# Language-model tower on one core: second mean from a column of wo's row sums, output projection and first gate products by halves, variance on ScalarE, two loads in two parts

## The chip, the cores and the metric

The kernel runs on one core of a Trainium2 chip. Five engines work side by side, each with its own queue of instructions in program order: TensorE (PE; its weight loads are PEld), VectorE (DVE), ScalarE (ACT), GpSimd (POOL) and SyncE (SP), which here issues nearly all DMAs. They meet only at semaphores. The metric is the device time of one execution in microseconds (us). Three runs of the kernel before gave 147.09, 147.24 and 147.28; the median is 147.24.

## The reference, cut to what matters

There are 2048 tokens, but only 128 different ids, and nothing in the model mixes positions other than through attention, in which each id counts as often as it occurs. So the kernel works on the 128 rows of the vocabulary, and spreads the result to the 2048 tokens at the end.

```
h  = rms(rms(emb[ids]) @ proj.T)                        # 128 different rows of 512
x1 = (h - mean(h)) / sqrt(var(h) + 1e-5)
q, k, v = split(x1 @ w_qkv.T + b_qkv)                    # w_qkv 1536 x 512
h2 = h + softmax(q k.T / sqrt(512)) @ v @ w_out.T + b_out
x2 = (h2 - mean(h2)) / sqrt(var(h2) + 1e-5)
routing = softmax(x2 @ gate_w.T + gate_b) + expert_bias  # 8 experts, the two largest kept
out = h2 + sum_e comb_e * (silu(x2 @ Wg_e.T) * (x2 @ Wu_e.T)) @ Wd_e.T   # 8 x 1408 x 512, 8 x 512 x 704
```

## The kernel before, in words

**Precision.** The large products run in the type fp32r, three times each: every fp32 operand is split in a high part (a copy that rounds, on ACT) and a low part (raw minus high, on DVE), and PE adds hi*hi, hi*lo and lo*hi. So each weight that arrives costs ACT one copy and DVE one subtraction before PE can use it. Small products (output projection, scores, attention) run in plain fp32, which shows as two matmul records per product.

**Staging.** Weights land by DMA in four raw slots and are split into three slots (`slot_hi`, `slot_lo`). wv, wq and wk use raw slots 1 to 3 first. The expert weights are 24 units: 16 gate/up units (unit u, 4 chunks of 704 columns; `split_hi(u, k)` L330, `split_lo(u, k)` L446) and 8 down units. A raw slot is loaded anew when both splits of what it holds are done, and a split slot is written anew when PE is done with it.

**Stages.** From 0 to about 11 us: embedding, first projection, first mean. From 11.5 to 22 us: `project(part)` (L739) for v, q, k, each of 12 matmuls of 512 columns: x hi*w hi, x lo*w hi, x hi*w lo. ACT scales each result (`qkv_scaled`, L359), PE turns it (`turn_part`) and DVE adds a bias. Then the output projection is put ahead of the attention product: vo = v @ wo (`value_out(n, c)`, L764, in two column halves n of 256, four chunks c), scores, exponential, turn of the probabilities, and two attention products probT @ vo[:, half] (L791, L794), with two one-column products of the row sums of vo (`vo_sum`, written by ACT's accumulator at L390), from which the mean of h2 comes early. DVE makes h2 by halves (`attended_half`, L601), the centred x2 by halves (`centred_half`, L606), and the variance (bn_stats, bn_aggr, L621 to L623), from which POOL makes k2, the inverse deviation. The scale k2 is applied only behind the gate products (to the logits at L632 and in silu at L343). PE turns the halves of x2, ACT and DVE split them (`turned_hi_half`, `turned_lo_half`), and `first_gate_up_sum` (L805) takes unit 0 with the router's eight columns beside it. The router (L629 to L656) picks two experts per row on DVE, with one exponential on ACT (L410), after which ACT loads the table of the silu (L414). From unit 1 on, `gate_up_chunk(u, c)` runs 24 matmuls of 352 columns for each unit.

**Order.** All order is written out by hand in each engine's queue; nothing reorders it. ACT's queue from the attention on is, before: the copy of vo half 0 and half 1 (L399, L400), split_hi(1, 0), split_hi(1, 1), high part of x2 turned, half 0 and half 1 (L403, L404), split_hi(1, 2), (1, 3), (2, 0), (2, 1), exponential of the router (L410), silu table (L414), silu(0) (L343), split_hi(2, 2), (2, 3), high part of h2, four splits of unit 3, silu(1). DVE's inter(1) follows silu(1), and behind it stands the first subtraction of unit 3 (L465), for which PE's unit 3 waits.

Of the kernel before, what the change touches and what calls it, by code (L numbers as in the profile page):

```python
# [36 lines left out]
def tower_program(nc, ids, embT, cols, rows, projT, wqkvT, woT, gate_up, down_left, down_right, out):  # L37
# [29 lines left out]
    with ExitStack() as ctx:  # L67
# [14 lines left out]
        wo = sb("wo", [P, DC, D])  # L82
# [58 lines left out]
        vo = sb("vo", [P, D])  # L141
# [12 lines left out]
        def st(i, n=1):  # L154
# [4 lines left out]
        bn2, mv2, u3, k2, lmax, lsum, linv = st(20, 6), st(26, 2), st(28), st(29), st(30), st(31), st(32)  # L159
        spare, bn_halves = st(34, 2), st(36, 12)  # L160
        hb_sum, hb_mean, h2_mean, vo_sum, rinv_d = st(48, 2), st(50), st(52), st(54, 2), st(56)
# [9 lines left out]
        vo_bank = [ps_gu[:, 3, 0:D // 2], ps_acc[:, 0:D // 2]]  # L171
        ps_h = [ps_x[:, 0:HW], ps_acc[:, 0:HW]]
        sumsq_wide, sumsq, scores = ps_gu[:, 3, 0:P], ps_gu[:, 3, 0:1], ps_t[:, 1, 0:P]
        weight_sum, attn_sum = ps_t[:, 1, P:P + 1], ps_gu[:, 2, 0:1]
# [18 lines left out]
        wv_in, wq_in, wk_in, wo_in = (sem(n) for n in ("wv_in", "wq_in", "wk_in", "wo_in"))  # L193
# [22 lines left out]
        hb_meaned, attn_summed, h2_meaned = sem("hb_meaned"), sem("attn_summed"), sem("h2_meaned")  # L216
        h2_ready, moments2, k2_ready, x2_ready, x2_turned, x2T_hi_ready, x2T_lo_ready = (
            sem(n) for n in ("h2_ready", "moments2", "k2_ready", "x2_ready", "x2_turned",
                             "x2T_hi_ready", "x2T_lo_ready"))
# [38 lines left out]
        def _(sp):  # L258
# [11 lines left out]
            for u in range(UNITS):  # L270
# [10 lines left out]
                if u >= RAW:  # L281
                    sp.wait_ge(hi_done, DC * (u - RAW + 1))
                    sp.wait_ge(lo_done, lo_count(u - RAW, DC - 1))
                n_cols = UNIT if u < GATES else CHUNKS * OUT_COLS[(u - GATES) // PAIRS]
# [16 lines left out]
        def _(pool):  # L301
# [16 lines left out]
            pool.wait_ge(moments2, 2)  # L318
            pool.tensor_scalar(u3, mv2[:, 1:2], LN_EPS, 1.0, ALU.add, ALU.mult).then_inc(moments2, 1)
            pool.wait_ge(moments2, 3)  # L320
            pool.tensor_tensor(k2, u3, exponent[:, 0:1], ALU.pow).then_inc(k2_ready, 1)

# [3 lines left out]
        def _(act):  # L326
# [3 lines left out]
            def split_hi(u, k):  # L330
                if k == 0:
                    act.wait_ge(raw_in[u % RAW], 16 * (u // RAW + 1))
                    split_slot_free(act, u)
# [20 lines left out]
            def qkv_hi(part, landed, chunks):  # L354
                act.wait_ge(landed, 16)
                for c in chunks:
                    act.activation(wqkv_hi[part][:, c], (wv, wq, wk)[part][:, c], ACT.Copy).then_inc(wqkv_hi_done, 1)  # L357
# [9 lines left out]
            qkv_hi(0, wv_in, range(3))  # L367
            def turned_hi_half(dst, n, source, ready):
                act.wait_ge(source, n + 1)
# [3 lines left out]
            turned_hi_half(x1T_hi, 0, x1_turned, x1T_hi_ready)  # L373
            turned_hi_half(x1T_hi, 1, x1_turned, x1T_hi_ready)
            qkv_hi(0, wv_in, range(3, DC))
# [3 lines left out]
            qkv_scaled(0)  # L379
            qkv_scaled(1)  # L380
            act.activation(gate_part(slot_hi, 0)[:, :, 0, HALF:], gate_w, ACT.Copy).then_inc(gate_split, 1)
# [6 lines left out]
            def vo_half(n):  # L388
                act.wait_ge(vo_done, n + 1)
                act.activation(vo[:, half_cols[n]], vo_bank[n], ACT.Copy,  # L390
                               accum_out=vo_sum[:, n:n + 1]).then_inc(vo_ready, 1)

            split_hi(0, 0)
            split_hi(0, 1)
            split_hi(0, 2)
            act.wait_ge(softmax_step, 1)
            act.activation(prob[:], scores, ACT.Exp, bias=nmax).then_inc(exp_ready, 1)
            split_hi(0, 3)
            vo_half(0)  # L399
            vo_half(1)  # L400
            split_hi(1, 0)
            split_hi(1, 1)
            turned_hi_half(x2T_hi, 0, x2_turned, x2T_hi_ready)  # L403
            turned_hi_half(x2T_hi, 1, x2_turned, x2T_hi_ready)  # L404
# [40 lines left out]
        def _(dve):  # L445
            def split_lo(u, k):  # L446
                if k == 0:
                    dve.wait_ge(raw_in[u % RAW], 16 * (u // RAW + 1))
                    split_slot_free(dve, u)
                dve.wait_ge(hi_done, DC * u + k + 1)  # L450
# [8 lines left out]
            def split_lo_two(u, k):  # L459
                if k == 0:  # L460
                    dve.wait_ge(raw_in[u % RAW], 16 * (u // RAW + 1))
                    split_slot_free(dve, u)
# [57 lines left out]
            dve.tensor_scalar(k_bias, cols_sb[:, BQKV + 2 * DC:BQKV + 3 * DC], SCALE, None, ALU.mult).then_inc(k_bias_ready, 1)  # L520
            for n in range(2):
# [12 lines left out]
            def qkv_lo(part, landed, chunks):  # L534
                dve.wait_ge(landed, 16)
                for c in chunks:
                    dve.wait_ge(wqkv_hi_done, part * DC + c + 2)
                    dve.tensor_tensor(wqkv_lo[part][:, c:c + 2], (wv, wq, wk)[part][:, c:c + 2],
                                      wqkv_hi[part][:, c:c + 2].bitcast(F32), ALU.subtract).then_inc(wqkv_lo_done, 2)

# [6 lines left out]
            def turned_lo_half(lo, hi, n, hi_ready, ready):  # L547
# [410 lines left out]
```

## Time and profile before

| what | value |
|---|---|
| median of three runs | 147.24 us |
| the profiled execution's own time | 146.54 us |
| its span | 144.9 us |
| PE busy | 136.6 us, 94% |
| weight loads busy | 127.6 us, 88% |
| DVE busy | 121.6 us, 84% |
| ACT busy | 102.3 us, 71% |
| DMA, mean over the span | 309 GB/s, 44.76 MB |
| chain that ended last | PE 80%, ACT 10%, issue 3%, DVE 2% |

The profiled execution is 0.7 us faster than the median of the runs; the 1.6 us between its time and its span lie around the recorded instructions. The granted TensorE clock is full in all 40 slices. Matmul ends are modelled and overlap the next start, so a difference of two starts is the better measure of a matmul than its duration.

### The profile page before, as it was taken

The page shows a single profiled execution, that of the slowest core. Times are in us where ns is not written, and L with a number is a line of the kernel's source. Part 1 is how long each engine was busy: PE and PEld are TensorE (multiplying, and loading weights), DVE is VectorE, ACT ScalarE, POOL GpSimd, SP SyncE. Part 2 cuts the span into 40 slices and gives each one's busy share as a digit, 9 for nine tenths or more (in the row PEclk, how much of TensorE's full clock was granted, in tenths as well). Part 3 has the DMA queues.
Part 4 walks back from the last instruction along what each step waited for, and adds up shares of the span by engine and source line. Part 5 has one row for each costly group of instructions (what it writes and reads, how often), then busy time and mean ns, then how long its engine had stood idle before and what let it go on. Part 6 is the DMA issues. An engine that isn't in the chain of part 4 may idle for free.

```text
span 144.9 us, 2530 instructions
## 1 busy us (share of the span) xinstructions
PE 136.6 (94%) x913; PEld 127.6 (88%) x913; DVE 121.6 (84%) x187; ACT 102.3 (71%) x177; POOL 3.4 (2%) x14
## 2 busy tenths in 40 slices
PE   7999999999997999999999999999999999999760
PEld 2977786779997999999999999999999999999650
DVE  2969995889979999999999999999999999722260
ACT  3249728669999987789998889886976788222340
POOL 2000400020000000000000000000000000000000
PEclk9999999999999999999999999999999999999999
DMA  3998999995398888899998999999989940277187
GB/s 98 415 430 342 402 418 429 434 413 218 98 375 330 361 289 326 325 326 354 398 351 348 343 303 396 393 347 381 360 289 344 362 189 0 81 235 255 49 289 254
DMA packets 9067, 44.76 MB, mean 309 GB/s; under 512 B 848, under 2 KB 4960, under 8 KB 5472
## 3 DMA queue, kind: packets, MB, share of 16 engines
q1 hardware_dynamic: 8912, 44.58, 81.0%
q8 instruction: 7, 0.11, 0.3%
q10 hardware_dynamic: 144, 0.02, 0.1%
q14 instruction: 4, 0.03, 0.1%
HBM read 40.41 MB, written 4.19 MB: 308 GB/s over the span
## 4 chain that ended last, share of the span: by engine, by line
PE 80%; ACT 10%; issue 3%; DVE 2%; DVEq 0%; ACTq 0%
PE ps_gu L844 35%; PE ps_acc L876 11%; PE ps_x L876 10%; ACT slot_hi L335 4%; PE ps_gu L890 3%; PE ps_t L855 3%; PE ps_gu L747 3%; PE ps_acc L701 2%; PE ps_t L890 2%; ACT interT_hi L357 2%; PE ps_acc L765 1%; PE ps_acc L722 1%; PE ps_x L722 1%; DVE slot_lo L465 1%; PE ps_gu L710 1%
## 5 line engine op out<-in xcount | busy, mean ns | idle before, releaser
L335 ACT ACTIVATE slot_hi<-raw 128x704 fp32r<-128x704 f32 x64 | 46.8, 786 | 2.4 <-DMA raw<-gate_up 2.3
L465 DVE TENSOR_TENSOR slot_lo<-raw,slot_hi 128x1408 fp32r<-128x1408 f32 x26 | 41.0, 1617 | 0.0
L844 PE MATMUL ps_gu<-slot_hi,x1T_hi 128*128 128x352 f32 x120 | 39.8, 331 | 0.9 <-DVE slot_lo L465 0.8
L844 PE MATMUL ps_gu<-slot_lo,x1T_hi 128*128 128x352 f32 x120 | 38.9, 324 | 0.0
L844 PE MATMUL ps_gu<-slot_hi,x1T_lo 128*128 128x352 f32 x120 | 38.8, 323 | 0.0
L456 DVE TENSOR_TENSOR slot_lo<-raw,slot_hi 128x816 fp32r<-128x816 f32 (+3 forms) x32 | 26.0, 884 | 0.0
L337 ACT ACTIVATE slot_hi<-raw 128x816 fp32r<-128x816 f32 (+3 forms) x32 | 23.0, 783 | 3.9 <-PE ps_acc L876 2.4
L844 PEld LDWEIGHTS ps_gu<-slot_hi,x1T_hi 128*128 128x128 f32 x120 | 22.6, 188 | 1.4 <-issue 1.3
L844 PEld LDWEIGHTS ps_gu<-slot_lo,x1T_hi 128*128 128x128 f32 x120 | 22.6, 188 | 0.0
L844 PEld LDWEIGHTS ps_gu<-slot_hi,x1T_lo 128*128 128x128 f32 x120 | 22.6, 188 | 0.0
L876 PE MATMUL ps_acc<-slot_hi,interT_hi 128*128 128x272 f32 x44 | 12.8, 292 | 0.0
L876 PE MATMUL ps_acc<-slot_lo,interT_hi 128*128 128x272 f32 x44 | 12.7, 288 | 0.0
L876 PE MATMUL ps_acc<-slot_hi,interT_lo 128*128 128x272 f32 x44 | 12.6, 286 | 0.0
L876 PE MATMUL ps_x<-slot_hi,interT_hi 128*128 128x240 f32 x44 | 12.1, 275 | 0.0
L876 PE MATMUL ps_x<-slot_lo,interT_hi 128*128 128x240 f32 x44 | 12.1, 275 | 0.0
L876 PE MATMUL ps_x<-slot_hi,interT_lo 128*128 128x240 f32 x44 | 12.1, 274 | 0.0
L343 ACT ACTIVATE qkv<-ps_gu,stat 128x352 f32<-128x352 f32 x16 | 8.8, 552 | 4.5 <-PE ps_gu L844 4.4
L452 DVE TENSOR_TENSOR slot_lo<-raw,slot_hi 128x704 fp32r<-128x704 f32 x12 | 10.3, 884 | 0.2 <-ACT slot_hi L335 0.2
L479 DVE SCALAR_TENSOR_TENSOR qkvT<-qkv,router,ps_gu 128x352 f32<-128x352 f32 x16 | 9.2, 576 | 1.3 <-ACT qkv L343 0.8
L252 DVE COPY raw<-ps_gu 128x272 f32<-128x272 f32 (+2 forms) x9 | 4.3, 483 | 5.2 <-PE ps_gu L890 5.1
L250 ACT ACTIVATE raw<-ps_gu 128x272 f32<-128x272 f32 (+2 forms) x9 | 3.8, 430 | 6.6 <-PE ps_gu L890 6.4
L876 PEld LDWEIGHTS ps_x<-slot_lo,interT_hi 128*128 128x128 f32 x44 | 8.3, 190 | 0.0
(177 smaller groups left out, 219.8 us busy)
## 6 DMA issues: line engine op xcount, KB each, us to landing
raw<-gate_up SPq DMA_DIRECT2D x16, 1408.0 KB, 8.5
raw<-down_left SPq DMA_DIRECT2D x4, 1496.0 KB, 8.9
raw<-down_right SPq DMA_DIRECT2D x4, 1320.0 KB, 8.2
raw<-wqkvT SPq DMA_DIRECT2D x3, 1024.0 KB, 8.7
out<-raw SPq DMA_DIRECT2D x4, 544.0 KB, 3.5
raw<-projT SPq DMA_DIRECT2D x2, 512.0 KB, 4.3
wo<-woT SPq DMA_DIRECT2D x1, 1024.0 KB, 13.6
out<-raw SPq DMA_DIRECT2D x2, 480.0 KB, 3.1
```

Of the source, the lines that this page charges most:

```text
L335: act.activation(gate_part(slot_hi, u)[:, k, :, 0:HALF], gate_raw(u, k), ACT.Copy).then_inc(hi_done, 1)
L337: act.activation(down_part(slot_hi, u, k), down_raw(u, k), ACT.Copy).then_inc(hi_done, 1)
L343: act.activation(silu[:, u % 2], ps_gu[:, 2 * (u % 2), 0:HALF], ACT.Silu, scale=k2).then_inc(silu_done, 1)
L452: dve.tensor_tensor(gate_part(slot_lo, u)[:, k, :, 0:HALF], gate_raw(u, k), gate_part(slot_hi, u)[:, k, :, 0:HALF].bitcast(F32), ALU.subtr ...
L456: dve.tensor_tensor(down_part(slot_lo, u, k), down_raw(u, k), down_part(slot_hi, u, k).bitcast(F32), ALU.subtract).then_inc(lo_done, 1)
L465: dve.tensor_tensor(slot_lo[:, u % SPLIT, 0:GATE_COLS].rearrange("p (c n) -> p c n", n=HALF + EXPERTS)[:, 2 * k:2 * k + 4, 0:HALF], raw[:, ...
L479: dve.scalar_tensor_tensor(out=inter[:, s * HALF:(s + 1) * HALF], in0=silu[:, u % 2], scalar=comb[:, e:e + 1], in1=ps_gu[:, 2 * (u % 2) + ...
L747: ins = pe.matmul(ps_gu[:, part], x[:, c], w[part][:, c], start=(n == 0 and c == 0), stop=(n == 2 and c == DC - 1))
L844: ins = pe.matmul(ps_gu[:, 2 * (u % 2) + g, 0:HALF], x[:, c], w[:, c, g, 0:HALF], start=(c == 0 and n == 0), stop=(c == DC - 1 and n == 2))
L855: ins = pe.transpose(ps_t[:, u % 2, (c - a) * P:(c - a + 1) * P], inter[:, c * P:(c + 1) * P], ident[:])
L876: ins = pe.matmul(acc[n], x[:, pair * CHUNKS + c], w[:, c], start=False, stop=(last and c == b - 1 and m == 2))
L890: ins = pe.matmul(gather_bank[i % GATHER_BANKS][:, k * OUT_COLS[n]:(k + 1) * OUT_COLS[n]], onehot[:, token:token + P], part[:, out_cols[n] ...
```

## The change

- wv is loaded in two DMAs of two chunks each, and unit 0 in two DMAs, chunks 2 and 3 first, then 0 and 1. wo is loaded into rows of 513 columns (so its pieces are 512 columns long instead of one run of 2048 per partition); the 513th column is filled by ACT with the row sums (`sum_wo`, four in-place copies with the accumulator).
- The projection over 257 columns gives the row sum of vo as a column of its own, and the attention product over it gives the mean: the one-column products and the accumulator reads of vo go.
- Half 1 of the columns is taken first everywhere (output projection, attention, h2, x2, turn, gate products). Its attention product stands ahead of the last two chunks of the other half's projection.
- The variance comes from ACT: a Square of x2 (512 columns) with the accumulator; bn_stats and bn_aggr go. ACT also makes the later half of x2 (Identity with a bias of minus the mean).
- In the first part, ACT's four copies of wv stand ahead of the turned x1, qkv_scaled(0) ahead of wk's copies, sum_wo(0) ahead of qkv_scaled(1), and sum_wo(1 to 3) ahead of the copies of k. DVE's first low part of wv stands between its two bn_stats, and the scale steps for POOL stand right behind c0.
- ACT's queue from the attention on: vo half 1, split_hi(0, later two), vo half 0, x2 turned half 1, split_hi(1, 0), x2's later half, x2 turned half 0, Square, split_hi(1, 1), (1, 2), (1, 3), (2, 0), (2, 1), exponential of the router; from there as before. DVE's last subtraction of unit 1 moves from behind the router to the middle of it.

```diff
-        wo = sb("wo", [P, DC, D])
+        wo = sb("wo", [P, DC, D + 1])
-        vo = sb("vo", [P, D])
+        vo = sb("vo", [P, D + 1])
...
+        LATER, FIRST = 0, 1
+        wide_cols = [slice(0, HW), slice(HW, D + 1)]
+        vo_bank = [ps_acc[:, 0:HW], ps_gu[:, 3, 0:HW + 1]]
+        att_bank = [ps_gu[:, 3, 0:HW], ps_x[:, 0:HW + 1]]
+        CHUNKS_OF = [(0, 1), (2, 3)]
+        SPLIT_ORDER = CHUNKS_OF[FIRST] + CHUNKS_OF[LATER]
...
-            for part, (dst, landed) in enumerate(((wv, wv_in), (wq, wq_in), (wk[:], wk_in))):
+            for n in range(2):
+                sp.dma_start(wv[:, 2 * n:2 * n + 2], wqkvT[0][:, 2 * n:2 * n + 2]).then_inc(wv_in[n], 16)
+            for part, (dst, landed) in enumerate(((wq, wq_in), (wk[:], wk_in)), 1):
...
-            sp.dma_start(wo[:], woT).then_inc(wo_in, 16)
+            sp.dma_start(wo[:, :, 0:D], woT).then_inc(wo_in, 16)
...
+                    sp.dma_start(raw[:, 0, first], units[0][:, first]).then_inc(unit0_in, 16)
+                    sp.dma_start(raw[:, 0, later], units[0][:, later]).then_inc(raw_in[0], 16)
...
-            qkv_hi(0, wv_in, range(3))
+            qkv_hi(0, wv_in, range(DC))
...
             qkv_hi(1, wq_in, range(DC))
-            qkv_hi(2, wk_in, range(DC))
             act.wait_ge(scales_ready, 1)
             qkv_scaled(0)
+            qkv_hi(2, wk_in, range(DC))
...
+            def sum_wo(c):
+                act.wait_ge(wo_in, 16)
+                act.activation(wo[:, c, 0:D], wo[:, c, 0:D], ACT.Copy, accum_out=wo[:, c, D:D + 1]).then_inc(wo_summed, 1)
+
+            sum_wo(0)
             qkv_scaled(1)
+            for c in range(1, DC):
+                sum_wo(c)
...
+            vo_half(FIRST, 1)
+            split_hi(0, SPLIT_ORDER[2])
+            split_hi(0, SPLIT_ORDER[3])
+            vo_half(LATER, 2)
+            turned_hi_half(x2T_hi, FIRST, x2_turned, x2T_hi_ready, 1)
             split_hi(1, 0)
+            act.wait_ge(h2_meaned, 2)
+            act.wait_ge(h2_ready, 2)
+            act.activation(x2[:, half_cols[LATER]], h2[:, half_cols[LATER]], ACT.Identity,
+                           bias=minus_mean).then_inc(x2_ready, 1)
+            turned_hi_half(x2T_hi, LATER, x2_turned, x2T_hi_ready, 2)
+            act.wait_ge(x2_ready, 2)
+            act.activation(qkv[:, 2], x2[:], ACT.Square, accum_out=squares).then_inc(squared, 1)
             split_hi(1, 1)
...
             for n in range(2):
                 dve.wait_ge(projected, n + 1)
                 dve.bn_stats(bn_halves[:, 6 * n:6 * n + 6], ps_h[n]).then_inc(moments, 1)
+                if n == 0:
+                    qkv_lo(0, 0, 1)
...
-            dve.bn_stats(bn2, h2[:]).then_inc(moments2, 1)
-            dve.wait_ge(moments2, 1)
-            dve.bn_aggr(mv2, bn2).then_inc(moments2, 1)
...
             dve.tensor_reduce(lmax, logits[:, 0:EXPERTS], AX.X, ALU.max, negate=True).then_inc(router_step, 1)
-            split_lo(1, 2)
+            split_lo(1, 3)
...
+            def attend(n, count):
+                pe.wait_ge(vo_ready, count)
+                pe.matmul(att_bank[n], probT[:], vo[:, wide_cols[n]], start=True, stop=True).then_inc(attended, 1)
+
+            attend(FIRST, 1)
+            value_out(LATER, 2)
+            value_out(LATER, 3).then_inc(vo_done, 1)
+            keep_busy(2, ps_gu[:, 2], HW)
...
+            turn_x2(FIRST, 1)
+            attend(LATER, 2)
+            keep_busy(1, ps_gu[:, 2], HW)
...
+                for g in range(2):
+                    for w, done in ((hi, hi_done), (lo, lo_done)):
+                        for c in CHUNKS_OF[FIRST]:
+                            pe.wait_ge(done, split_count(c))
+                            product(g, x2T_hi, w, c, first=(w is hi and c == CHUNKS_OF[FIRST][0]))
+                turn_x2(LATER, 2)
```

## Rows read from the trace of the kernel before

**Rows 1.** The chain that ended last, in order: start us, us, what.

```profile
31.77 2.83 ACT slot_hi L335 x4
...
34.59 0.36 ACT router L410 x2
...
42.50 1.63 DVE slot_lo L465
...
44.26 4.09 PE ps_gu L844 x24
```

**Rows 2.** PE's waits from 44 to 136: waiter, releaser, us, times, longest.

```profile
PE ps_gu L844 <- DVE slot_lo L465: 0.8, 1, 0.8
```

**Rows 3.** Timeline of DVE, 24 to 50: start us, us, what, [idle before].

```profile
34.37 0.16 DVE L635 TENSOR_REDUCE stat<-router 128x1 f32<-128x8 f32 x1
...
42.00 0.58 DVE L479 SCALAR_TENSOR_TENSOR qkvT<-qkv,router,ps_gu 128x352 f32<-128x352 f32 x1 [0.77 <-ACT qkv L343]
```

**Rows 4.** Timeline of PE, 0 to 24.

```profile
11.46 1.48 PE L747 MATMUL ps_gu<-interT_hi,x1T_hi 128*128 128x512 f32 x4
...
17.11 0.66 PE L694 MATMUL ps_gu<-ident,qkv 128*128 128x128 f32 x4 [0.22 <-ACT qkv L361]
```

**Rows 5.** Timeline of DVE, 0 to 24.

```profile
12.66 1.21 DVE L538 TENSOR_TENSOR interT_lo<-raw,interT_hi 128x1024 fp32r<-128x1024 f32 x1
```

**Rows 6.** Timeline of POOL, 0 to 24.

```profile
14.59 1.63 POOL L316 TENSOR_TENSOR stat<-stat,exponent 128x2 f32<-128x2 f32 x1 [12.77 <-DVE stat L564]
```

**Rows 7.** Timeline of ACT, 0 to 24.

```profile
1.16 1.28 ACT L364 ACT_TABLE_LOAD   x1 [1.16 <-PEq L952]
...
3.92 0.63 ACT L364 ACTIVATE hb<-raw 128x512 f32<-128x512 f32 x1 [1.48 <-DMA raw<-embT]
...
9.32 1.67 ACT L357 ACTIVATE interT_hi<-raw 128x512 fp32r<-128x512 f32 x3 [4.57 <-DMA raw<-wqkvT]
...
11.70 2.70 ACT L357 ACTIVATE interT_hi<-raw 128x512 fp32r<-128x512 f32 x5
...
16.39 0.67 ACT L361 ACTIVATE qkv<-ps_gu,stat 128x512 f32<-128x512 f32 x1
...
22.02 0.84 ACT L385 ACTIVATE qkv<-ps_gu,stat 128x256 f32<-128x256 f32 x2 [2.49 <-PE ps_gu L747]
```

**Rows 8.** The page's DMA issues, wo: KB each, us to landing.

```profile
wo<-woT SPq DMA_DIRECT2D x1, 1024.0 KB, 13.6
```

**Rows 9.** Timeline of SP, 0 to 60: issue of wo.

```profile
4.51 0.44 SPq L266 DMA_DIRECT2D wo<-woT  x1
```

**Rows 10.** DMA queues, the stretch 2.4 to 3.4 (embT).

```profile
DMA packets 132, 0.26 MB, mean 264 GB/s; under 512 B 10, under 2 KB 10, under 8 KB 132
```

**Rows 11.** DMA queues, the stretch 4 to 6 (projT).

```profile
DMA packets 212, 0.80 MB, mean 401 GB/s; under 512 B 16, under 2 KB 16, under 8 KB 212
```

**Rows 12.** DMA queues, the stretch 15 to 18 (wo).

```profile
DMA packets 200, 1.32 MB, mean 439 GB/s; under 512 B 32, under 2 KB 32, under 8 KB 52
```

**Rows 13.** Timeline of PE, 24 to 50.

```profile
26.80 1.11 PE L765 MATMUL ps_acc<-wo,qkvT 128*128 128x256 f32 x4
...
27.89 0.68 PE L791 MATMUL ps_x<-vo,probT 128*128 128x256 f32 x2
...
29.73 0.44 PE L694 MATMUL ps_t<-ident,x 128*128 128x128 f32 x2
...
30.64 0.59 PE L810 MATMUL ps_gu<-slot_hi,x1T_hi 128*128 128x360 f32 x2
```

**Rows 14.** Timeline of ACT, 24 to 50.

```profile
27.95 0.39 ACT L390 ACTIVATE vo<-ps_acc 128x256 f32<-128x256 f32 x1 [1.33 <-PE ps_acc L765]
...
28.23 0.19 ACT L390 ACTIVATION_READ_ACCUMULATOR vo<-ps_acc 128x1 f32 x1
...
28.32 1.46 ACT L335 ACTIVATE slot_hi<-raw 128x704 fp32r<-128x704 f32 x2
...
31.49 0.38 ACT L370 ACTIVATE x1T_hi<-ps_t 128x256 fp32r<-128x256 f32 x1 [0.90 <-PE ps_t L694]
```

More of the change, by code:

```diff
@@ L192, in tower_program @@
         proj_in = [sem(f"proj_in{n}") for n in range(2)]
-        wv_in, wq_in, wk_in, wo_in = (sem(n) for n in ("wv_in", "wq_in", "wk_in", "wo_in"))
+        wv_in = [sem(f"wv_in{n}") for n in range(2)]
+        wq_in, wk_in, wo_in, wo_summed = (sem(n) for n in ("wq_in", "wk_in", "wo_in", "wo_summed"))
+        unit0_in = sem("unit0_in")
         raw_in = [sem(f"raw_in{i}") for i in range(RAW)]
@@ L283, in _ @@
                     sp.wait_ge(lo_done, lo_count(u - RAW, DC - 1))
+                if u == 0:
+                    first, later = (slice(two[0] * 2 * HALF, (two[1] + 1) * 2 * HALF)
+                                    for two in (CHUNKS_OF[FIRST], CHUNKS_OF[LATER]))
+                    sp.dma_start(raw[:, 0, first], units[0][:, first]).then_inc(unit0_in, 16)
+                    sp.dma_start(raw[:, 0, later], units[0][:, later]).then_inc(raw_in[0], 16)
+                    continue
                 n_cols = UNIT if u < GATES else CHUNKS * OUT_COLS[(u - GATES) // PAIRS]
@@ L564, in _ @@
             dve.tensor_scalar(u2[:, 1:2], u2[:, 0:1], LN_EPS, var, ALU.mult, ALU.add).then_inc(scale_step, 1)
-            qkv_lo(1, wq_in, (0, 2))
-            qkv_lo(2, wk_in, (0, 2))
+            turned_lo_half(x1T_lo, x1T_hi, 0, x1T_hi_ready, x1T_lo_ready, 1)
+            turned_lo_half(x1T_lo, x1T_hi, 1, x1T_hi_ready, x1T_lo_ready, 2)
+            for c in range(1, DC):
+                qkv_lo(0, c, 1)
+            for part in (1, 2):
+                qkv_lo(part, 0)
+                qkv_lo(part, 2)
             add_bias(0, ps_gu[:, 0], v_turned, v_ready)
@@ L810, in product @@
                     return pe.matmul(ps_gu[:, g, 0:n_cols], x[:, c], w[:, c, g, 0:n_cols], start=first, stop=last)
-                for n in range(2):
-                    two = range(2 * n, 2 * n + 2)
-                    pe.wait_ge(x2T_hi_ready, n + 1)
-                    pe.wait_ge(gate_split, 2)
-                    for g in range(2):
-                        for c in two:
-                            pe.wait_ge(hi_done, c + 1)
-                            product(g, x2T_hi, hi, c, first=(c == 0))
-                        if n == 0 and g == 0:
-                            turn_x2(1)
-                        if n == 0:
-                            for c in two:
-                                pe.wait_ge(lo_done, c + 1)
-                                product(g, x2T_hi, lo, c)
@@ L826, in first_gate_up_sum, with split_count @@
-                for g in range(2):
-                    for c in range(DC):
-                        pe.wait_ge(x2T_lo_ready, c // 2 + 1)
-                        product(g, x2T_lo, hi, c)
-                    for c in range(2, DC):
-                        pe.wait_ge(lo_done, c + 1)
-                        ins = product(g, x2T_hi, lo, c, last=(c == DC - 1))
+                def split_count(c):
+                    return SPLIT_ORDER.index(c) + 1
+                pe.wait_ge(gate_split, 2)
+                pe.wait_ge(x2T_hi_ready, 1)
@@ new lines, in first_gate_up_sum @@
+                pe.wait_ge(x2T_hi_ready, 2)
+                for g in range(2):
+                    for c in CHUNKS_OF[LATER]:
+                        pe.wait_ge(hi_done, split_count(c))
+                        product(g, x2T_hi, hi, c)
+                for g in range(2):
+                    for c in CHUNKS_OF[LATER]:
+                        pe.wait_ge(lo_done, split_count(c))
+                        product(g, x2T_hi, lo, c)
+                    for c in CHUNKS_OF[LATER]:
+                        pe.wait_ge(x2T_lo_ready, 2)
+                        ins = product(g, x2T_lo, hi, c, last=(c == CHUNKS_OF[LATER][-1]))
```

149 lines of the change are left out of this document (62 added, 87 removed).

## The prediction

> **What bounds the kernel now.** I read the chain that ended last first. The reader sees a chain that alternates between engines up to unit 3 and then is PE alone: from 44.26 on 24 matmuls follow 24 matmuls [rows 1]. The waits confirm it: between 44 and 136 us PE waits once, 0.8 us, for DVE's first subtraction of unit 3 (42.50 + 1.63 = 44.13) [rows 1, 2]. So everything behind 44.26 is a fixed length, and the change touches nothing in it. It is worth what it moves the start of unit 3, one for one.
>
> What sets that start is read next. DVE's subtraction follows inter(1), for which DVE had idled 0.77 us on ACT's silu(1) [rows 3]. ACT has no gap from 31.77 on: four splits, the router's exponential at 34.59, and then a fixed list (table load, silu(0), two splits, h2, four splits) down to silu(1). The exponential has two conditions that come together: ACT is through its splits at 31.77 + 2.83 = 34.60, DVE's maximum ends at 34.53 [rows 1, 3]. So the question is one number: when does ACT reach the router's exponential? ACT's list from there to silu(1) is the same in both kernels.
>
> **Part 1, ACT's list between the turned x2 and the exponential.** Before, both halves of x2 are split at 31.49, behind two splits of unit 1, and four splits follow. After, Square stands there and five splits follow, as only split_hi(1, 0) is ahead. A split costs 0.68 start to start (2.83 for four less 1.46 for two, halved) [rows 1, 14]. Square of 512 columns takes 0.63 [rows 7], of which 0.1 overlaps the next, as the splits' ends do, and the accumulator read behind it adds 0.09 (28.23 to 28.32) [rows 14]: 0.63 net. The turned half costs 0.28 (0.38 less the overlap). So if T is the start of the last turned half, the exponential comes at T + 0.28 + 0.63 + 5 x 0.68 = T + 4.31. Before it was 34.59 - 31.49 = 3.1. The change pays only if T falls by over 1.2 us.
>
> **Part 2, from the copies of k to T.** Let s be how much earlier than 22.02 [rows 7] ACT starts on k. Scores, exponential and the first value_out run as before, with 257 columns for 256, which I cost at nothing (one column of 256 is under 1 ns per pass by these rows). The first attention product now starts where value_out(1, 2) stood, 26.80 - s, and its two passes take 0.44 start to start, 0.68 in all [rows 13]. The last two chunks of the projection come behind it: 26.80 + 0.44 + 1.11 = 28.35 - s, so ACT copies the later half of vo at 28.4 - s, against 27.95 [rows 13, 14]. That half lost what the first one gained.
> x2's first half: before, 1.16 us passed from the end of its attention product (27.89 + 0.68 = 28.57) to its turn at 29.73; the same three DVE steps (mean, h2, subtraction) stand there after, so its turn is at 27.48 + 1.16 = 28.64 - s, lasts 0.44, and ACT splits it by 29.5 - s. Eight products at 0.17 (4.09 over 24 [rows 1]; the pair at 30.64 agrees [rows 13]) take 1.36, and only then PE turns the other half, 0.45: T = 31.35 - s. The other half of x2 is ready before: its attention product ends near 29.5 - s, h2 and ACT's copy take half a microsecond each. bn_stats and bn_aggr are DVE's and hid behind ACT; I price their loss at zero. DVE's added last subtraction of unit 1 fits too: the last of the three low parts of unit 1 that stand ahead of the logits needs ACT's split_hi(1, 2), which is 1.4 us and more ahead of the exponential.
> Exponential: 31.35 + 4.31 - s = 35.66 - s. Against 34.59: **1.07 - s later.**
>
> **Part 3, s without the load.** PE's turn of v waited 0.22 us for qkv_scaled(0), counted from a modelled end that overlaps by 0.16 [rows 4]; ACT did it at 16.39, behind wk's copies and behind POOL's power, which ended at 14.59 + 1.63 = 16.22 [rows 6, 7]. Moving the scale steps forward frees it: about 0.38. The copy of wv's last chunk, started 11.70 and done 12.32, held the first product pass of v (1.48 us for four) [rows 4, 7]; with all of wv copied first that 0.37 is free, but the third pass needs DVE's low parts, which ended at 13.87 [rows 5] and now, behind the scale steps and cut in three, end up to 0.3 later, so I give nothing for it. DVE's new subtraction between the bn_stats waits for half of wv, 1.2 us ahead of the 9.32 at which the whole landed [rows 7]; it costs about 0.05. Together s = 0.33, with bounds 0 (all eaten by DVE) and 0.8 (both stalls gone).
>
> **Part 4, the load of wo.** ACT now waits for wo in front of qkv_scaled(1) and the copies of k. One sum costs 0.61 (a 512-column copy is 2.70 - 0.62 over four, 0.52 [rows 7], and the read 0.09), qkv_scaled(1) 0.6 (0.67 less overlap). If wo lands at W, ACT starts on k at W + 0.05 + 0.61 + 0.59 + 3 x 0.61 = W + 3.1. Before, W = 4.51 + 13.6 = 18.1 [rows 8, 9]: 21.2, in time for s = 0.33 (21.7). But the row of 513 columns cuts wo's 8 KB runs into 2 KB ones, and the halves of wv are 4 KB runs. The queue moved 439 GB/s with 8 KB packets, 401 with 4 KB and 264 with 2 KB, the last while traffic started [rows 10 to 12]. wv's 1.05 MB costs 2.61 for 2.39, +0.22. For wo the line through the two settled points (0.30 and 0.16 us a packet, so 0.096 for 2 KB) gives 343 GB/s and +0.67; the bound is +1.58 at 264, and nothing on the other side. I take the line, W = 19.0: the copies of k start at 22.1, s = -0.06.
> The trace's packet sizes speak against a rule of the Trainium skill (DMA: Bandwidth & Descriptors, Specifications), that line rate needs only 512 B or more; by it W stays 18.1 and the sum would be 0.74. No row here shows 2 KB packets in steady traffic.
>
> **Sum.** 1.07 + 0.06 = 1.13, which I round to +1.1 us: the profiled execution's 146.54 would be 147.6, and the median 147.24, 0.7 above it, becomes **148.3**. Unit 0 in halves is worth nothing: ACT reaches its first split behind the copies of k. Unit 1 must be there for ACT at about 29.5, and landed by 28; PE idles more ahead of units 2 and 3, at a granted clock that stood full through the gap of 0.8 before.
>
> **The rivals.**
> *A, wo is fast or half fast.* W = 18.1 to 18.6 and s = 0.33: +0.74, 148.0. Same sign; part of the forecast's range.
> *B, wo crawls.* W = 19.9 makes s = -1.0: +2.1, 149.3. For it: the only 2 KB row; against: it is the start of traffic.
> *C, no difference.* s = 0.8, both stalls gone and wo early: +0.27, on the upper edge of what is no change; the router's own steps may give another 0.1.
> *D, faster.* DVE, not ACT, is what ends the stage. DVE is relieved of bn_stats, bn_aggr, half of the centring, and of the last subtraction of unit 1 between comb and inter(0), 0.8 us. If its list alone set 44.13, unit 3 would start 0.8 earlier: 146.4. For it: DVE hardly idles from 28 to 41. Against it: the 0.77 that it idled for silu(1) [rows 3]. It decides from the point at which T comes before 30.3, that is s over 1.0.
> *E, Identity,* a function that the trace of before lacks, makes ACT load a table, 1.28 [rows 7] and perhaps twice: 149.6 and more.
>
> **How the numbers follow.** Forecast with A 0.58, B 0.13, E 0.02: slower 0.73. C 0.13, which I call the same (within 0.2%, 0.3 us, what a measurement can tell). D and anything of its sign 0.14. The forecast's own range is 147.7 to 148.9. The range to hold 8 in 10 goes from 147.1, which takes in C, to 149.4, which takes in B.
>
> **What would show it.** ACT's first sum starts when wo lands, near 19.0 (18.1 kills part 4), the copies of k at 22.1. T near 31.4. The router's exponential near 35.7 with ACT busy before it and DVE's maximum done half a microsecond earlier. PE's unit 3 near 45.4, behind a wait for DVE's L465 line of over 1 us, and from there the old length of 100.6 us. It is wrong if T falls below 30.3, or if DVE no longer waits for silu(1), or if ACT's busy stretch ahead of silu(1) has room that the list above does not show.

## The result, and the profile after

The changed kernel takes **148.95 us** (median of 4 runs, 148.81 to 149.16); the kernel before, beside it on the same chip, 147.26 (4 runs, 147.09 to 147.30). The ratio is 1.0118, 95% interval 1.009 to 1.0145: slower, by 1.69 us, where 1.1 was forecast. The profiled execution after took 148.81 with a span of 147.0, so its span grew by 2.1 us over the 144.9 of before.

The page of the kernel after (busy time; the chain's shares by engine; one of its DMA queues):

```profile
span 147.0 us, 2525 instructions
...
PE 135.8 (92%) x907; PEld 126.5 (86%) x907; DVE 120.8 (82%) x187; ACT 105.4 (72%) x186; POOL 3.6 (2%) x14
...
q14 instruction: 5, 0.04, 0.1%
...
PE 77%; ACT 7%; DMA 4%; DVE 3%; issue 3%; SPq 1%; DVEq 0%; ACTq 0%
```

The chain that ended last, kernel after (start us, us, what):

```profile
2.58 6.46 DMA raw<-wqkvT
...
9.06 0.64 ACT interT_hi L375
...
9.72 0.69 DVE interT_lo L553
...
10.41 0.35 DVE stat L558
...
32.27 0.72 ACT qkv L434 x2
32.98 3.40 ACT slot_hi L353 x5
36.39 0.28 ACT router L441 x2
...
44.20 1.63 DVE slot_lo L495
...
45.96 4.10 PE ps_gu L875 x24
```

Two things are new against [rows 1]. The chain begins with the load of wv's first half and goes through its copy and its low part into the bn_stats of the embedding. And ahead of the router's exponential stand Square and its read, 0.72 together, and five splits, 3.40, where four took 2.83. From the subtraction on the order is the old one. PE's waits from 44 to 140 (waiter, releaser, us, times, longest) answer [rows 2]:

```profile
PE ps_gu L875 <- DVE slot_lo L495: 1.1, 1, 1.1
```

ACT's timeline, kernel after (start us, us, line, operation, idle before and its releaser):

```profile
18.69 0.62 ACT L402 ACTIVATE wo<-wo 128x512 f32<-128x512 f32 x1
...
22.56 0.84 ACT L411 ACTIVATE qkv<-ps_gu,stat 128x256 f32<-128x256 f32 x2 [0.74 <-PE ps_gu L770]
...
30.73 0.51 ACT L430 ACTIVATE x<-h,stat 128x256 f32<-128x256 f32 x1
31.99 0.38 ACT L389 ACTIVATE x1T_hi<-ps_t 128x256 fp32r<-128x256 f32 x1 [0.74 <-PE ps_t L717]
32.27 0.62 ACT L434 ACTIVATE qkv<-x 128x512 f32<-128x512 f32 x1
32.79 0.20 ACT L434 ACTIVATION_READ_ACCUMULATOR qkv<-x 128x1 f32 x1
32.88 3.51 ACT L353 ACTIVATE slot_hi<-raw 128x704 fp32r<-128x704 f32 x5
36.29 0.28 ACT L441 ACTIVATE router<-router,stat 128x8 f32<-128x8 f32 x1
```

The execution is read at six marks: the end of the embedding's projection on PE, the first product of v, ACT's copies of k (L411), T (the last turned half, L389), the router's exponential (L441), the first product of unit 3. The lengths between them are read in the two traces; all marks but the first, a modelled end, are starts:

| stretch | before | after | forecast |
|---|---|---|---|
| start to the end of the projection | 9.26 | 9.80 | as before |
| to the first product of v | 2.20 | 2.68 | 2.25 |
| to the copies of k | 10.56 | 10.08 | 10.6 |
| to T | 9.47 | 9.43 | 9.33 |
| to the exponential | 3.07 | 4.30 | 4.31 |
| to unit 3 | 9.70 | 9.67 | as before |
| to the end of the span | 100.64 | 101.04 | 100.6 |

So the 2.10 us are +0.54, +0.48, -0.48, -0.04, +1.23, -0.03 and +0.40. Two of them need care. The 0.54 is the execution's: projT took 4.7 us to landing where the profile before has 4.3 (the page's medians), and in two kernels of below that load wv whole as before, the projection ended as late, at 9.98 and 9.87. The profile of before shows an early one (its 146.54 is 0.7 below its median). It can't simply be taken off the later marks of the changed kernel, though: those follow the landing of wv's first half, as the next part shows, and in the control (experiment 1) the projection ended at 9.41 and the later marks stood where they stand here. The 0.40 lies behind all computing: from the end of DVE's last copy to the end of the span pass 4.8 us, before 4.3.

**The +0.48.** DVE's timeline, kernel after:

```profile
8.11 0.43 DVE L558 BATCH_NORM_STATS2 stat<-ps_x 128x6 f32<-128x256 f32 x1 [0.24 <-PE ps_x L745]
9.72 0.69 DVE L553 TENSOR_TENSOR interT_lo<-raw,interT_hi 128x512 fp32r<-128x512 f32 x1 [1.18 <-ACT interT_hi L375]
10.33 0.42 DVE L558 BATCH_NORM_STATS2 stat<-ps_acc 128x6 f32<-128x256 f32 x1
...
35.57 0.16 DVE L659 TENSOR_REDUCE stat<-router 128x1 f32<-128x8 f32 x1
```

DVE idles 1.18 us for ACT's copy of wv's first half; the second bn_stats stands behind it and starts 0.53 after PE has closed its bank at 9.80. The half landed at 2.58 + 6.46 = 9.04, only 0.3 ahead of the 9.32 of [rows 7], where 1.2 was forecast. The last row is the router's maximum, over at 35.73: half a microsecond ahead of the exponential.

**Why it landed late.** DMA queues in the stretch from 6 to 8 us, when wv is what lands next. Kernel before (wv whole):

```profile
DMA packets 130, 0.89 MB, mean 444 GB/s; under 512 B 16, under 2 KB 16, under 8 KB 27
```

Kernel after (two loads, each of one half of every 8 KB row of HBM):

```profile
DMA packets 154, 0.57 MB, mean 283 GB/s; under 512 B 16, under 2 KB 16, under 8 KB 154
...
DMA packets 536, 1.27 MB, mean 422 GB/s; under 512 B 18, under 2 KB 18, under 8 KB 536
```

The second line is another stretch of the kernel after, 15.5 to 18.5, with wo in 2 KB packets. The 4 KB pieces of wv moved 283 GB/s and wo's 2 KB pieces 422: the size of the packets alone does not explain the low rate. Experiment 2 tries the place of the pieces.

### The profile page after: what moved, and what is told of

Same layout as the page of the kernel before. It is cut to its first block, busy times and chain, and to the rows that moved or that the text cites. A ratio compares the mean times of both kernels' runs of the same rounds, so it can differ in the third digit from the quotient of the medians.

```text
span 147.0 us, 2525 instructions
## 1 busy us (share of the span) xinstructions
PE 135.8 (92%) x907; PEld 126.5 (86%) x907; DVE 120.8 (82%) x187; ACT 105.4 (72%) x186; POOL 3.6 (2%) x14
## 4 chain that ended last, share of the span: by engine, by line
PE 77%; ACT 7%; DMA 4%; DVE 3%; issue 3%; SPq 1%; DVEq 0%; ACTq 0%
PE ps_gu L875 35%; PE ps_acc L907 11%; PE ps_x L907 10%; PE ps_gu L770 6%; ACT slot_hi L353 5%; DMA raw<-wqkvT 4%; PE ps_gu L921 3%; PE ps_t L886 3%; PE ps_t L921 2%; PE ps_t L717 1%; DVE slot_lo L495 1%; PE ps_gu L835 1%; PE ps_gu L790 1%; PE ps_t L802 1%; ACT qkv L361 1%
## 5 line engine op out<-in xcount | busy, mean ns | idle before, releaser
L907 PEld LDWEIGHTS ps_x<-slot_hi,interT_lo 128*128 128x128 f32 x44 | 8.4, 190 | 0.0
L907 PEld LDWEIGHTS ps_x<-slot_hi,interT_hi 128*128 128x128 f32 x44 | 8.3, 190 | 0.0
```

The costliest lines, as they stand in the source:

```text
L907: ins = pe.matmul(acc[n], x[:, pair * CHUNKS + c], w[:, c], start=False, stop=(last and c == b - 1 and m == 2))
```

## The experiments

The medians of the kernel before were 147.27 beside experiments 1 to 4, 147.16 beside 5 to 8 and 147.14 beside 9 to 12. "The control" is the changed kernel again.

**1. The control.**

> The changed kernel again, as the control on this chip: 148.9 us. Its profile tells what of the first 12 us is particular to one execution: the projection's first load landed at about 6.0 us and the two halves of wv at 9.05 and 10.3. If these repeat within 0.1, the late start belongs to the kernel; if proj lands near 5.5 as in the profile of before, 0.5 us of the difference between the two profiles was one execution's.

149.16, ratio 1.0138 (1.0115 to 1.0162). The change is slower again, by 1.89 us, and the marks from the copies of k on are those of above within 0.1 (22.60, 32.05, 36.35, 46.03). The expectation's two signs come out apart. PE's first product of the projection started at 5.72, where the profile after has 6.10, and the projection ended at 9.41: that lateness was one execution's. ACT's copy of wv's first half started at 9.09, where the profile after has 9.06: that landing belongs to the kernel. DVE's timeline of the control:

```profile
9.75 0.69 DVE L553 TENSOR_TENSOR interT_lo<-raw,interT_hi 128x512 fp32r<-128x512 f32 x1 [1.54 <-ACT interT_hi L375]
10.36 0.42 DVE L558 BATCH_NORM_STATS2 stat<-ps_acc 128x6 f32<-128x256 f32 x1
```

So from the projection's end to the first product of v pass 3.11 us here, against 2.68 in the profile after and 2.20 before: the wait behind the half of wv costs 0.91, not 0.48. In experiments 4 and 5, which have the same load, the length is 3.41 and 2.97. The profile after shows the smallest cost of the four, because its projection was late too.

**2. The halves of wv contiguous in HBM.** Same two loads, same packets of 4 KB, other places:

```diff
-sp.dma_start(wv[:, 2 * n:2 * n + 2], wqkvT[0][:, 2 * n:2 * n + 2])
+sp.dma_start(wv[:, 2 * n:2 * n + 2], wvT[n])
+"wvT": chunked(wv.T).reshape(P, 2, DC // 2, D).transpose(1, 0, 2, 3),
```

> The changed kernel with the two halves of wv laid out one behind the other in HBM, so that each is read as one contiguous run instead of 4 KB rows at a pitch of 8 KB; nothing else. Theory (the pitch is what made the halves slow, 283 GB/s in 6 to 8 us): they move at the 401 GB/s of the 4 KB packets of projT, the first lands at about 8.1 and the second at 9.4, DVE's wait between its two bn_stats (0.5 us) goes, and the total falls 0.4 to 0.5, to 148.5. Rival (two DMAs of 4 KB packets are slow whatever the layout): landings at 9.05 and 10.3 as they are, 148.9.

148.58, ratio 1.0101 (1.0076 to 1.0125): 0.58 faster than the control. DMA queues of this kernel, 6 to 8 us:

```profile
DMA packets 222, 0.79 MB, mean 397 GB/s; under 512 B 28, under 2 KB 28, under 8 KB 222
```

The rate rises from 283 to 397 GB/s with packets of the same size, still short of the 444 of the whole load. The second bn_stats starts at 9.93 (10.36 in the control). In the five traces with halves of rows (after, 1, 3, 4, 5) the rate is 283, 270, 272, 293 and 307, in the three with a contiguous source (2, 10, 11) it is 397, 379 and 330. So the distance of the pieces in HBM is most of the cost of the split load; the first half still does not land at the 8.1 that was forecast but about 8.66.

**3. DVE's first low part of wv behind both bn_stats.**

```diff
-                if n == 0:
-                    qkv_lo(0, 0, 1)
...
-            for c in range(1, DC):
+            for c in range(DC):
                 qkv_lo(0, c, 1)
```

> The changed kernel with DVE's low part of wv's chunk 0 moved from between the two bn_stats to ahead of that of chunk 1. Theory (DVE waits there 0.5 us with the mean behind it): the second bn_stats starts at 9.8 instead of 10.3 and the first product of v 0.5 us earlier. What that is worth in the end: the last low part of wv ends when DVE has done the same work, so the third pass of v ends where it did and the total stays within 0.1 of 148.9. Rival (the start of the products is what counts): the total falls by 0.5, to 148.4.

148.77, ratio 1.0105 (1.0082 to 1.0127): 0.39 faster, between the two forecasts. PE's timeline of this kernel:

```profile
11.71 1.19 PE L768 MATMUL ps_gu<-interT_hi,x1T_hi 128*128 128x512 f32 x4
12.74 1.08 PE L768 MATMUL ps_gu<-interT_hi,x1T_lo 128*128 128x512 f32 x4
13.66 1.86 PE L768 MATMUL ps_gu<-interT_lo,x1T_hi 128*128 128x512 f32 x4
```

The first product comes 0.8 before the control's 12.52, but the third pass, on wv's low parts, takes 1.86 us where the kernel after takes 1.39: DVE does the low part later and PE meets it there. Half of what the first mark gains is gone at the copies of k (22.25 against 22.60).

**4. One split moved ahead of the last turned half of x2.** ACT idles 0.74 there; a split fits in.

```diff
+            split_hi(1, 1)
             turned_hi_half(x2T_hi, LATER, x2_turned, x2T_hi_ready, 2)
...
-            split_hi(1, 1)
             split_hi(1, 2)
```

> The changed kernel with split_hi(1, 1) ahead of the later half's turned copy on ACT, where ACT idles 0.74 us; the list behind the turned copy is then one split shorter. Theory (ACT's list from the turned copy to the router's exponential is the bound, T + 0.28 + 0.63 + a split each 0.68): the split takes 0.68 of the idle time, T moves by less than 0.05, exponential 36.3 to 35.6, total 0.65 less, 148.3. Rival (DVE or the router ends the stage): the exponential waits for DVE's maximum and the total stays within 0.2.

148.51, ratio 1.0086 (1.0056 to 1.0116): 0.65 faster. ACT's timeline:

```profile
32.84 0.39 ACT L389 ACTIVATE x1T_hi<-ps_t 128x256 fp32r<-128x256 f32 x1
33.12 0.62 ACT L435 ACTIVATE qkv<-x 128x512 f32<-128x512 f32 x1
33.64 0.19 ACT L435 ACTIVATION_READ_ACCUMULATOR qkv<-x 128x1 f32 x1
33.74 2.83 ACT L353 ACTIVATE slot_hi<-raw 128x704 fp32r<-128x704 f32 x4
36.47 0.30 ACT L441 ACTIVATE router<-router,stat 128x8 f32<-128x8 f32 x1
```

From T to the exponential 3.63 instead of 4.30: one split of 0.68, as part 1 counts it. ACT's list did set the exponential. DVE's maximum in the same kernel:

```profile
36.27 0.16 DVE L659 TENSOR_REDUCE stat<-router 128x1 f32<-128x8 f32 x1
```

It ends at T + 3.59, 0.04 ahead of the exponential; in the kernel after it ended at T + 3.74. There DVE's second low part of unit 1 started at 33.70, 0.95 behind the first, when ACT's split for it was done; here the two start 0.80 apart. That is how an edit on ACT can give 0.65 though DVE's maximum had stood only 0.56 ahead of the exponential.

**5. The variance by bn_stats and bn_aggr again,** without the Square; all else as changed.

```diff
-            act.activation(qkv[:, 2], x2[:], ACT.Square, accum_out=squares).then_inc(squared, 1)
...
+            dve.bn_stats(bn2, h2[:]).then_inc(squared, 1)
+            dve.bn_aggr(mv2, bn2).then_inc(squared, 1)
```

> The changed kernel with the variance back on DVE (bn_stats and bn_aggr of h2 behind h2's later half, as before) and no Square on ACT. Theory (ACT's list is the bound): Square's 0.63 leaves the list, turned copy to exponential 4.30 to 3.67, total 148.5 against 149.2 for the control. Rival (DVE ends the stage once it has these 0.8 us again): the exponential waits for DVE's maximum, total within 0.2 of 149.1.

148.53, ratio 1.0074 (1.0037 to 1.0111): below the control by 0.63 in the median and by 0.0064, 0.9 us, in the ratio; the control ran beside another set of runs of the kernel before, so I take 0.6 to 0.9. DVE's maximum in this kernel:

```profile
35.73 0.16 DVE L661 TENSOR_REDUCE stat<-router 128x1 f32<-128x8 f32 x1
```

T to the exponential is 3.81, not the 3.67 that removing 0.63 leaves: the maximum ended at 35.73 + 0.16 = 35.89 and the exponential began at 35.93. With the Square gone DVE's list is the later one, by 0.14.

**6. The early part of the change undone** (wv whole, ACT's and DVE's old order up to the copies of k, wo's sums kept).

```diff
-            for n in range(2):
-                sp.dma_start(wv[:, 2 * n:2 * n + 2], ...)
+            sp.dma_start(wv, wqkvT[0]).then_inc(wv_in[0], 16)
...
-            qkv_hi(0, wv_in, range(DC))
+            qkv_hi(0, wv_in, range(3))
...
+            qkv_hi(0, wv_in, range(3, DC))
             qkv_hi(1, wq_in, range(DC))
+            qkv_hi(2, wk_in, range(DC))
             qkv_scaled(0)
-            qkv_hi(2, wk_in, range(DC))
```

> The changed kernel with its first part as it was before: wv in one load, three copies of it ahead of the turned x1, DVE's low parts of wv in pairs and behind bn_stats, the scale steps behind them, qkv_scaled(0) behind wk's copies. Theory (the late start of 1.0 us outweighs the 0.48 that the new order gives back inside the projections): copies of k at 22.05 instead of 22.6, total 0.5 less than the control, 148.65. Rival (the start is covered by DVE's work anyway, and the new order is a net gain): total 149.1 to 149.5.

148.57, ratio 1.0090 (1.0052 to 1.0127): about 0.5 faster than the changed kernel by the medians, with intervals that overlap (the control's begins at 1.0115). The time came as forecast, the mark did not: the copies of k were to start at 22.05 and start at 22.73, later than the control's 22.60, behind a projection that ended at 9.98. From the projection's end that is 12.75 us, against 13.19 in the control and 12.76 in the profile after. And 0.3 of the gain lies at the end of the kernel, where this trace takes 8.94 us from PE's last wait to the end and the control 9.26. So the early part as a whole did not bring the copies of k forward; that it loses is likely, by a few tenths, but not shown. ACT's timeline of this kernel:

```profile
19.25 0.63 ACT L402 ACTIVATE wo<-wo 128x512 f32<-128x512 f32 x1 [1.35 <-DMA wo<-woT]
...
22.73 0.84 ACT L411 ACTIVATE qkv<-ps_gu,stat 128x256 f32<-128x256 f32 x2 [0.34 <-PE ps_gu L768]
```

Here wo landed at 19.2 and ACT waited 1.35 us for it, yet PE's products were the last to come, by 0.34.

**7. wv whole, and the low part behind both bn_stats** (the loads of 6 with the DVE order of 3).

```diff
+            sp.dma_start(wv, wqkvT[0]).then_inc(wv_in[0], 16)
...
-            for c in range(1, DC):
+            for c in range(DC):
                 qkv_lo(0, c, 1)
```

> The changed kernel with wv in one load and DVE's first low part behind the mean (both undone, the rest of the new order kept). Theory: whole wv lands at 9.3, where the halves landed at 9.05 and 10.3, so no wait for a DMA is left ahead of the mean; ACT's four copies in a row end at 11.5 and hold the turned copy of x1 by 0.3; copies of k at 22.2, total 148.7, and a spread of runs below the control's 0.4. Rival (halves help, the wait alone was the fault): slower than the kernel with only the low part moved (148.77), by 0.3 or more.

149.15, ratio 1.0104 (1.0014 to 1.0193): no gain over 3; by the medians a loss of 0.38, as the rival said, while the ratios to the kernel before (1.0105 in 3) are the same. The theory wanted 148.7. Only its times are read; the profile of 8 shows the same start, with the copies of k 12.88 behind the projection's end.

**8. Numbers 4, 5 and 7 together.**

```diff
+            split_hi(1, 1)
             turned_hi_half(x2T_hi, LATER, x2_turned, x2T_hi_ready, 2)
-            act.activation(qkv[:, 2], x2[:], ACT.Square, accum_out=squares)
...
+            dve.bn_stats(bn2, h2[:]).then_inc(squared, 1)
```

> The kernel of wv whole and low part behind, and with it split_hi(1, 1) ahead of the later turned copy, and the variance on DVE. If the three causes add (0.4 for the start, 0.65 for the split, 0.63 for Square), the total is 149.16 - 1.7 = 147.5, a shade above the kernel before. If they share one bound, less than 1.3 of it comes.

148.53, ratio 1.0085 (1.005 to 1.0121), where 147.5 was expected: of three gains only one came. ACT's timeline:

```profile
19.66 0.63 ACT L401 ACTIVATE wo<-wo 128x512 f32<-128x512 f32 x1 [0.43 <-DMA wo<-woT]
...
23.00 0.84 ACT L410 ACTIVATE qkv<-ps_gu,stat 128x256 f32<-128x256 f32 x2 [0.21 <-PE ps_gu L769]
...
32.72 2.83 ACT L352 ACTIVATE slot_hi<-raw 128x704 fp32r<-128x704 f32 x4
36.24 0.30 ACT L438 ACTIVATE router<-router,stat 128x8 f32<-128x8 f32 x1 [0.70 <-DVE stat L658]
```

T (32.44) to the exponential is 3.80, as in 5 with one split less: ACT now idles 0.70 for DVE's maximum of the logits. With bn_stats and bn_aggr back on DVE, the split and the Square stand in front of the same bound, DVE's list at about T + 3.8, and only the first of them to go is worth anything. The third gain, of the start, did not come in 7 either. This trace also has 92.23 us from unit 3 to PE's last wait, where the other traces have 91.81 to 91.94; one more wait, of 0.20 for a copy of DVE at 127.37, is part of that, and the rest is not explained. At the start, PE's third pass of v took 1.96 us, and wo landed at 19.6.

**9. On the kernel before: only DVE's scale steps and qkv_scaled(0) moved forward.**

```diff
+            act.wait_ge(scales_ready, 1)
+            qkv_scaled(0)
             qkv_hi(2, wk_in, range(DC))
-            act.wait_ge(scales_ready, 1)
-            qkv_scaled(0)
...
(DVE: the scale steps ahead of qkv_lo(0, wv_in, (0,)) and of the turned low halves)
```

> The kernel before with one part of the change: the three scale steps for POOL ahead of the low parts of wv on DVE, and qkv_scaled(0) ahead of wk's copies on ACT. Theory (PE's wait for qkv_scaled(0), 0.38 us with its overlap, was real, but the steps push DVE's low parts of wv 0.65 back, on which the third pass of v waits): the two nearly cancel, total within 0.3 of the kernel before. Rival (the new order is a free gain as in the prediction, 0.38): 0.3 to 0.5 faster.

147.19, ratio 1.0005 (0.9985 to 1.0026), five rounds: no difference. The wait before PE's turn of v is gone (18.01 stands without one, [rows 4] has 0.22 at 17.11), but PE waits 0.28 for DVE's low part of the turned x at 13.83, which the scale steps pushed back. The stall was moved, not removed.

**10. On the kernel before: the whole early part of the change, with contiguous halves.** The order and loads of the change up to the copies of k, without wo's sums and with the source of 2; behind them nothing is changed.

```diff
+            for n in range(2):
+                sp.dma_start(wv[:, 2 * n:2 * n + 2], wvT[n]).then_inc(wv_in[n], 16)
...
+                if n == 0:
+                    qkv_lo(0, 0, 1)
```

> The kernel before with the whole first part of the change (wv in halves, four copies of it in a row, first low part between the two bn_stats, scale steps first, qkv_scaled(0) ahead of wk), but with the halves contiguous in HBM. Theory: in the changed kernel this start brought the copies of k at 12.4 us behind the end of the first projection, against 12.8 before; the same 0.3 to 0.4 comes here and reaches the end one for one: total 0.35 faster, ratio 0.9975. Rival (ACT's list behind the turned x2 absorbs it): no difference.

147.07, ratio 0.9985 (0.9963 to 1.0008): not told apart from no change, nor from the forecast of 0.9975. Its copies of k come 12.27 after the projection's end, those of the kernel before 12.76, but one trace of each is thin: over the kernels of this section that length runs from 12.3 to 13.5.

**11. Numbers 2 and 4 together.**

```diff
-sp.dma_start(wv[:, 2 * n:2 * n + 2], wqkvT[0][:, 2 * n:2 * n + 2])
+sp.dma_start(wv[:, 2 * n:2 * n + 2], wvT[n])
...
+            split_hi(1, 1)
             turned_hi_half(x2T_hi, LATER, x2_turned, x2T_hi_ready, 2)
```

> The changed kernel with contiguous halves of wv and split_hi(1, 1) ahead of the later turned copy, both alone worth about 0.6. Theory (two independent terms, one in the start of the products, one in ACT's list): 1.2 less than the changed kernel, ratio to before 1.005, 147.9. Rival (a shared bound): ratio 1.008 or more.

147.82, ratio 1.0041 (1.002 to 1.0061), best of the changed kernels: the two gains add, 0.58 and 0.65 alone, 1.3 to 1.4 together. It is still slower than before. Its chain shows what comes next:

```profile
5.38 14.33 DMA wo<-woT
...
19.74 0.72 ACT wo L402 x2
20.46 0.58 ACT qkv L379
21.04 1.68 ACT wo L402 x5
...
22.78 0.48 ACT qkv L411
```

Here nothing of PE stands between wo's landing at 19.71 and the copies of k: the wait of part 4, which the profile after does not show, ends last as soon as wo comes a little later. W + 3.07 is the prediction's W + 3.1.

**12. On the kernel before: one more split ahead of the last turned half of x2.**

```diff
+            split_hi(1, 2)
             turned_hi_half(x2T_hi, 1, x2_turned, x2T_hi_ready)
-            split_hi(1, 2)
```

> The kernel before with split_hi(1, 2) ahead of the second turned copy of x2 on ACT, in its idle 0.9 us: three splits instead of four behind it. Theory (in the kernel before the router's exponential had two conditions that ended together, ACT's splits at 34.60 and DVE's maximum at 34.53): ACT comes 0.6 earlier, waits for the maximum, and the total stays within 0.2. Rival (ACT's list alone is the bound): 0.6 faster.

147.10, ratio 0.9998 (0.998 to 1.0015), five rounds: no difference. ACT's timeline (an execution whose start came 3 us late; only the idle time is read):

```profile
38.10 0.30 ACT L410 ACTIVATE router<-router,stat 128x8 f32<-128x8 f32 x1 [0.64 <-DVE stat L635]
```

What the split frees on ACT, 0.68, is spent waiting for DVE's maximum of the logits, 0.64. In the kernel before the two lists end together, as was read from [rows 1, 3], so ACT alone could not be sped up there; in the changed one ACT was 0.56 behind DVE, and the same edit gave 0.65 (experiment 4 shows where the rest comes from).

## Why the forecast held, and where it was off

The time is inside the range and on the forecast side; 0.65 us of the lateness were not in the forecast of 148.3 (0.86 by the control). Most of the lateness is the term that the forecast rests on, ACT's list of part 1: 1.23 of the 1.69 us. With the other lengths behind the copies of k, -0.04, -0.03 and +0.40, that makes 1.56, so the medians (1.69, and 1.89 in the control) leave 0.13 to 0.33 for the start up to the copies of k. By its own steps:

- **Part 1, right to 0.01.** T to the exponential 4.30, forecast 4.31, with ACT without a gap and DVE's maximum done 0.56 earlier. Experiment 4 takes out one split and is worth its price, 5 the Square and is worth 0.49 of its 0.63 in the trace, until DVE's list takes over, at T + 3.59 in 4 and at T + 3.77 in 5.
- **Part 2, right to 0.1.** Copies of k to T 9.43, forecast 9.33. The earlier first half and the later second half came out as the walk through PE's and ACT's queues gave it. No experiment tries this part by itself; it is read from the trace. The 257-column projection cost nothing that can be seen (0.380 us for 0.379).
- **Part 3, wrong in a term of the sum.** DVE's low part between the bn_stats was priced 0.05. It cost 0.48 in the profile after and 0.91 in the control, because the half of wv was put 1.2 us ahead of the whole, at 8.1, and landed at 9.04. Gains of 0.48 between the first product and the copies of k (forecast 0.38, ahead of wo's bound) hid it in the profile after, so that counted from the projection's end s came out as 0 where -0.06 was forecast: the right number from two errors, and luck of one execution. In the control the same count gives -0.43, and the medians above say -0.1 to -0.3. Experiments 2 and 3 each give back 0.4 to 0.6 of this step; what the early part as a whole is worth 6 leaves open, between nothing and a loss of 0.5.
- **Part 4, the wrong transfer slowed down.** The prediction charged wo's 2 KB pieces a rate of 343 GB/s and wv's 4 KB pieces next to nothing. wo moved 422, wv 283. The figure of 264 that carried the line was traffic at its start, not 2 KB packets. By the rule cited, from the Trainium skill (DMA: Bandwidth & Descriptors, Specifications), 512 B are enough for line rate; wo's 422 GB/s agree with it, wv's 283 do not, though its pieces are larger. 2's 397 say that the distance of the pieces in HBM is the reason. W nevertheless was nearly as forecast: in the profile after wo was issued 0.67 later (5.18 for 4.51) behind the added load and ACT found it there at 18.69, so it landed by then; in the control ACT waited 0.27 for it and began at 19.10. In seven of the kernels above, the control among them, ACT waited for it, by 0.16 to 1.35 us, and began to sum at 18.8 to 19.8. The margin is a few tenths, and in 11 it is gone.
- **Behind the exponential.** 9.67 to unit 3, as before; a wait of 1.1 ahead of it, as forecast; the granted clock shows no fall there. The marks themselves, forecast at 22.1, 35.7 and 45.4, stand at 22.56, 36.29 and 45.96, half a microsecond late. With the 0.54 of the projection's end taken off they would fit within 0.1, but the control, with only 0.15 to take off, has 22.60, 36.35 and 46.03: there the start of the copies of k is 0.35 late, and all behind it with it.
- **The end, not forecast.** "The old length of 100.6" became 101.04. This 0.4 is the larger part of the 0.65 that the forecast lacks; the start has the rest. It stands behind DVE's last copy. The page of after has five packets of instruction loads in queue q14, before had four, and the fifth falls into the last two microseconds. DMA queues of the kernel after from 145 to 147:

```profile
DMA packets 211, 0.19 MB, mean 97 GB/s; under 512 B 17, under 2 KB 210, under 8 KB 210
...
q1 hardware_dynamic: 210, 0.19, 26.9%
q14 instruction: 1, 0.01, 1.0%
```

From PE's last wait to the end pass 9.17 to 9.26 us in the seven kernels whose trace has such a packet there, and 8.76 to 8.97 in the six that have none. That is a correlation, and not all of the difference: 6 and 8 are changed kernels without such a packet and still take 8.94, where the kernel before takes 8.76. What loads, and whether it delays the last stores, was not tried and stays open.

The rivals: A and B differed only in wo. A was right that wo is fast, but with wv's wait its time of 148.0 was not; B's crawl did not come, and its 149.3 lies nearer to the measured 148.95 than the forecast does, but for other reasons. C needed the early part to gain 0.8; alone, on the kernel before, its order gains nothing (9), and with contiguous halves at most 0.5 by the interval (10). D, DVE as the bound of the stage, is false for the changed kernel as it stands, but true about half a microsecond further on (5 and 8). E is false: Identity took 0.51 at 30.73 without a table load.

None of the kernels here beats the one before clearly; 10 (147.07) and 12 (147.10) have the lowest times.

## What to carry to other kernels

Before moving work onto an engine, look how far ahead of the next engine its list ends: here ACT and DVE met at the exponential within 0.07 us, so the 1.2 us added to ACT cost 1.23, and the 0.68 taken from it brought nothing. Before splitting a load so that its first half can be used early, look where the two halves lie in the source: here halves of rows landed 0.4 later than contiguous ones (9.04 and 8.66). And queue nothing behind the wait for a load that was not waiting for it before: moving one subtraction from there gave 0.39. When two parts of a forecast cancel, check each by its own mark in the trace; the sum alone would have passed a price that was ten times too low. And read such a mark in more than one execution: the price was 0.48 in one profile of the same kernel and 0.91 in the next.

## What the runs showed of the hardware

- Halves of 8 KB rows, as 4 KB packets at an 8 KB distance, moved 283 GB/s from 6 to 8 us (270, 272, 293 and 307 in experiments 1, 3, 4 and 5); the same bytes in packets of the same size from a contiguous source 397 (experiment 2; 379 and 330 in 10 and 11), whole rows 444 (428 to 455 in 6, 8, 9 and 12).
- 2 KB packets cut only by the destination's row of 513 columns, from a contiguous source, moved 422 GB/s beside 439 for 8 KB ones.
- The landing of a first load differs between executions by half a microsecond and more (the projection ended between 9.26 and 10.12), which is as much as the effects under study. Lengths between marks repeat better, but only where no load stands between them: the copies of k to T took 9.41 to 9.47 in thirteen traces, the projection's end to the first product of v 2.68 and 3.11 in two of the same kernel.
